# Turning the activations tile by tile between the units of the product that reads them

### What does this kernel compute?

```python
xn = _layernorm(x, axis=-1)
x = x + _L3_gnn_ref(xn, edge_index, ...) + _L3_mix_ref(xn[None], ...)[0]
x = x + _L3_ffn_ref(_layernorm(x, axis=-1)[None], ...)[0]
```

### What was edited?

A class `Flip` takes the place of the transposition stage at eight places of the code: the normalisations that enter the mixing blocks of layers 0 and 3 and the experts of layer 1, the weighted experts of layers 0 and 1, the second transposition of layer 1's mixing, the attention of layer 3, and that of layer 1's graph, which runs for two layers. It writes into the block of the product that reads the tiles. The first four row tiles are made, turned and halved as a head; each later tile of trip i + 1 is turned ahead of a unit of trip i, by the same engines as before. Row tiles have two slots of `tmp` and two PSUM banks of their own instead of four; the product keeps four banks, and two slots of `tmp` instead of four. Loops of four trips become a loop of two trips and two written-out trips. In layer 3's mixing some buffers move, and the 4 MB load of `xn_dram` and three rows are started by the flip, in the sync engine's program, instead of by the product. In layer 1's experts the flip goes beside the small product with `b2`, and the product with `w2` joins the same block. The scaled transpositions, the other normalisations and the first transposition of layer 1's mixing stay stages of their own.

```diff
+def run_trips(eng, trips, flip, trip, beside):
+    if not flip:
+        with eng.Fori(0, trips) as i:
+            trip(i, lambda j: None)
+        return
+    head, each = beside
+    head()
+    if eng is flip.k.nc.vector or eng is flip.k.nc.scalar:
+        behind(eng, (flip.k.loaded, 0))
+    if trips == 1:
+        trip(0, lambda j: [each(j, r) for r in range(RING)] if j < LOOPS - 1 else None)
+        return
+    with eng.Fori(0, LOOPS - 2) as i:
+        trip(i, lambda j: each(i, j))
+    trip(LOOPS - 2, lambda j: each(LOOPS - 2, j))
+    trip(LOOPS - 1, lambda j: None)
+class Flip:
+    def __init__(self, k, make, dst, src=None, gain=None, bias=None, turn=False, store=None, copies=(), needed=True):
+        self.k, self.make, self.dst, self.src, self.gain, self.bias = k, make, dst, src, gain, bias
+        self.store, self.needed, self.weights = store, needed, None
+        self.turn_base = k.whi.base
+        turn = WeightTurn(k) if turn else None
+        self.turn = turn
+        block = k.block
+        @block.sync
+        def _(sp):
+            self.store_tiles(sp, 0, (0, 1))
+            if turn:
+                turn.sync(sp)
+            start_copies(k, sp, copies)
+            self.store_tiles(sp, 0, (2, 3))
+        @block.scalar
+        def _(act):
+            if turn:
+                turn.scalar(act)
+            if gain is not None:
+                act.activation(k.bank[RING + 3], gain, ACT.Copy).then_inc(k.biased.sem, 1)
+        if turn:
+            turn.finish()
+        done(k, loaded=16 * len(copies), biased=int(gain is not None))
+        k.joins = True
+    def slot(self, j):
+        return self.k.tmp[:, 2 + j % 2, :]
+    def psum(self, j):
+        return self.k.bank[RING + 1 + j % 2]
+    def follows(self, i, j):
+        c, r = (i + 1, j + 1) if j < RING - 1 else (i + 2, 0)
+        return None if isinstance(c, int) and c >= LOOPS else (c, r)
+    def make_tile(self, dve, c, j):
+        k = self.k
+        if self.store is not None:
+            dve.wait_ge(k.ring[j % 2].sem, c * 32 + k.ring[j % 2].count(16 + 16 * (j // 2)))
+        if self.gain is None:
+            self.make(dve, c, j, self.slot(j), None).then_inc(k.made.sem, 1)
+            return
+        t = tile_of(c, j)
+        dve.scalar_tensor_tensor(self.slot(j), self.src[:, t, :], k.meanvar[:, t, 0:1], k.bank[RING + 3],
+                                 ALU.subtract, ALU.mult).then_inc(k.scaled.sem, 1)
+    def lower_tile(self, dve, c, j):
+        k, dst = self.k, self.dst
+        dve.wait_ge(k.flip_hi.sem, c * RING + k.flip_hi.count(j + 1))
+        dve.tensor_tensor(dst[:, KC:2 * KC, bass.ts(tile_of(c, j), P)],
+                          self.psum(j).rearrange("p (c n) -> p c n", c=KC),
+                          dst[:, 0:KC, bass.ts(tile_of(c, j), P)], ALU.subtract).then_inc(k.flip_lo.sem, 1)
+    def vector(self, dve):
+        k = self.k
+        def head():
+            if self.gain is not None:
+                dve.wait_ge(k.biased.sem, k.biased.count(0))
+            self.make_tile(dve, 0, 0)
+            self.make_tile(dve, 0, 1)
+            if self.turn:
+                self.turn_vector(dve, self.turn, self.turn_base)
+            for j in range(RING):
+                self.lower_tile(dve, 0, j)
+                if j < RING - 1:
+                    self.make_tile(dve, (j + 2) // RING, (j + 2) % RING)
+            if self.weights:
+                self.weights.vector(dve)
+        def each(i, j):
+            nxt = self.follows(i, j)
+            if nxt:
+                self.make_tile(dve, *nxt)
+            self.lower_tile(dve, i + 1, j)
+        return head, each
...
+        def upper(c, j):
+            act.wait_ge(k.flipped.sem, c * RING + k.flipped.count(j + 1))
+            act.activation(dst[:, 0:KC, bass.ts(tile_of(c, j), P)],
+                           self.psum(j).rearrange("p (c n) -> p c n", c=KC), ACT.Copy).then_inc(k.flip_hi.sem, 1)
...
+    def turns(self, pe):
+        k = self.k
+        def tile(c, j):
+            pe.wait_ge(k.made.sem, c * RING + k.made.count(j + 1))
+            if not (isinstance(c, int) and c == 0 and j < 2):
+                pe.wait_ge(k.flip_lo.sem, c * RING + k.flip_lo.count(j - 1))
+            for b in range(KC):
+                last = pe.transpose(self.psum(j)[:, b * P:(b + 1) * P], self.slot(j)[:, b * P:(b + 1) * P],
+                                    k.identf[:, :])
+            last.then_inc(k.flipped.sem, 1)
+        def head():
+            for j in range(RING):
+                tile(0, j)
+        return head, lambda i, j: tile(i + 1, j)
+    def store_tiles(self, sp, c, tiles):
+        k = self.k
+        if self.store is None:
+            return
+        for j in tiles:
+            sp.wait_ge(k.made.sem, c * RING + k.made.count(j + 1))
+            sp.dma_start(self.store(tile_of(c, j)), self.slot(j)).then_inc(k.ring[j % 2].sem, 16)
...
+            if flip and quantizes:
+                flip.stores(sp)
             if turn:
                 turn.sync(sp)
             if joins and copies:
                 behind(sp, (k.valued, RING), (k.lo, RING), (k.loaded, 0))
             start_copies(k, sp, copies)
+            if flip and not quantizes:
+                flip.stores(sp)
             if reload:
                 end_copies(k, sp, copies)
                 for sem, dst, src in reload:
@@ -393,13 +630,18 @@
         @block.tensor
         def _(pe):
             if joins:
-                behind(pe, (k.wlo, 0))
+                behind(pe, (k.wlo, 0), (k.flip_lo, 0))
                 if needs == "all":
                     behind(pe, (k.lo, RING))
-            with pe.Fori(0, trips) as i:
+            def trip(i, beside):
                 if joins and needs == "chunk":
                     pe.wait_ge(k.lo.sem, i * k.lo_step + k.lo_start + RING + k.lo_step)
                 for j in range(width):
+                    beside(j)
+                    if flip and flip.needed and (j == 0 or trips == 1):
+                        pe.wait_ge(k.flip_lo.sem, i * RING + k.flip_lo.count(RING * (j + 1)))
                     pe.wait_ge(k.valued.sem, i * width + k.valued.count(j + 1 + RING - width))
                     if pairs2:
@@ -408,16 +650,27 @@
                     if quantizes and j == 1:
                         turn.sums(pe, i)
+            run_trips(pe, trips, flip, trip, flip and flip.turns(pe))
+        if flip:
+            flip.weights = turn
...
         def value_program(eng):
             if joins:
-                behind(eng, (k.valued, RING), (k.lo, RING), (k.loaded, 0))
+                behind(eng, (k.valued, RING), (k.lo, RING))
+                if not flip:
+                    behind(eng, (k.loaded, 0))
+                if k.stored_rows and not flip:
+                    behind(eng, (k.ring[0], 16), (k.ring[1], 16))
             if needs_copies:
                 eng.wait_ge(k.loaded.sem, k.loaded.count(16 * len(copies)))
             vector = value_on == "vector"
-            with eng.Fori(0, trips) as i:
+            def trip(i, beside):
                 if quantizes and not vector:
                     turn.magnitudes(eng, i)
                 for j in range(width):
+                    beside(j)
                     if quantizes and j == 2:
                         (turn.quantize if vector else turn.upper)(eng, i)
                     if quantizes and vector and j == 3:
@@ -428,14 +681,14 @@
                         eng.wait_ge(k.aux.sem, i * width + k.aux.count(j + 1))
                     if halves:
-                        eng.wait_ge(k.lo.sem, i * width + k.lo.count(j + 1 + RING - width))
+                        eng.wait_ge(k.lo.sem, i * width + k.lo.count(j + 1 + RING - width + RING - slots))
                     sig = k.step if eng is nc.vector or value_on == "vector" else k.astep
                     def chain(ins, s, n=n, sig=sig):
                         ins.then_inc(sig.sem, 1)
                         eng.wait_ge(sig.sem, i * (width * (steps - 1)) + sig.count(j * (steps - 1) + s))
-                    value(eng, i, j, k.bank[j][0:rows_out, 0:cols_out], k.tmp[0:rows_out, j, 0:cols_out],
+                    value(eng, i, j, k.bank[j][0:rows_out, 0:cols_out], k.tmp[0:rows_out, j % slots, 0:cols_out],
                           chain).then_inc(k.valued.sem, 1)
                     if stats is not None:
                         eng.wait_ge(k.valued.sem, i * width + k.valued.count(RING + j + 1))
@@ -445,22 +698,27 @@
                 if quantizes and vector and width < 4:
                     turn.lower(eng, i)
+            run_trips(eng, trips, flip, trip, flip and (flip.vector(eng) if vector else flip.scalar(eng)))
...
+def input_norm(k, tiles, copies, beside):
     moments_stage(k, k.x, EPS, tiles=tiles)
     xn = k.ins["xn_dram"]
-    transpose_stage(k, normalise(k, k.x), k.F(0), turn=True, copies=copies,
-                    store=lambda t: xn[bass.ds(t, 1), :, :].rearrange("a p d -> p (a d)"))
```

(144 more changed lines are left out.)

76 lines of the change are left out of this document (51 added, 25 removed).

### Where does the old version spend its time?

How to read it: one execution, slowest core, us unless ns; L and a number is a source line. 1 busy time by engine, 2 the same in 40 slices (tenths; PEclk the granted TensorE clock), 3 DMA queues, 4 the chain that set the end, 5 groups by cost and what they waited for, 6 DMA issues and landing times. The chain is left out here.

```text
span 6524.6 us, 111093 instructions
## 1 busy us (share of the span) xinstructions
PE 5311.9 (81%) x31740; PEld 2831.7 (43%) x32297; DVE 4029.2 (62%) x6494; ACT 1988.1 (30%) x3450; POOL 1852.6 (28%) x1466
## 2 busy tenths in 40 slices
PE   8979599988797879986787999376879876958898
PEld 3444244444342246652324665143434664423343
DVE  7864711344347978884697888755373666463665
ACT  0142111122220058852004886202222443220221
POOL 0013212000024347743434774201313420230110
PEclk9978699988999989998998999688889998979899
DMA  1030111111113135411413452103020001201101
GB/s 38 0 152 33 56 53 48 52 50 58 45 70 102 42 81 121 107 42 52 121 47 74 107 120 50 37 13 131 13 87 24 1 0 54 74 35 58 39 18 36
DMA packets 364161, 382.25 MB, mean 59 GB/s; under 512 B 197776, under 2 KB 262992, under 8 KB 363008
## 3 DMA queue, kind: packets, MB, share of 16 engines
q1 hardware_dynamic: 364032, 380.69, 19.9%
HBM read 292.35 MB, written 79.89 MB: 57 GB/s over the span
## 5 line engine op out<-in xcount | busy, mean ns | idle before, releaser
L313 PE MATMUL banks<-weights,store 128*128 128x512 bf16 (+3 forms) x6958 | 1405.1, 356 | 158.9 <-PEq L741 36.5
L313 PE MATMUL banks<-store 128*128 128x512 bf16 (+3 forms) x5260 | 1034.6, 344 | 235.1 <-DVE moments L2785 118.8
L313 PE MATMUL banks<-store,weights 128*128 (+1 forms) x4269 | 980.1, 388 | 146.0 <-PEq L3138 78.4
L313 PEld LDWEIGHTS banks<-weights,store 128*128 (+1 forms) x7080 | 687.7, 101 | 859.2 <-issue 233.2
L525 POOL TENSOR_TENSOR store<-tmp,store 128x512 f32 (+2 forms) x412 | 467.0, 1138 | 2028.4 <-ACT store L501 1613.2
L313 PEld LDWEIGHTS banks<-store 128*128 128x128 bf16 (+2 forms) x5344 | 440.4, 99 | 803.9 <-DVE moments L2785 239.2
L3036 ACT ACTIVATE banks<-banks 128x512 f32<-128x512 f32 x1024 | 594.4, 584 | 517.4 <-PE banks L2992 516.9
L313 PEld LDWEIGHTS banks<-store,weights 128*128 128x128 bf16 x4368 | 433.3, 100 | 692.9 <-issue 184.8
L2785 DVE CUSTOM_DVE_ANT_0 store<-banks,store 128x2048 bf16<-128x2048 f32 x256 | 574.9, 2289 | 51.4 <-POOL store L2804 18.1
L2930 POOL TENSOR_TENSOR store<-store 128x512 bf16<-128x512 f32 x384 | 439.9, 1159 | 254.2 <-ACT store L3047 254.1
L3017 PE MATMUL banks<-store 128*128 128x129 bf16 x3072 | 374.1, 222 | 54.1 <-POOL store L2930 53.9
(11 more groups left out here) (374 smaller groups left out, 7095.9 us busy)
## 6 DMA issues: line engine op xcount, KB each, us to landing
store<-k_dram SPq DMA_DIRECT2D x192, 256.0 KB
store<-at_dram SPq DMA_DIRECT2D x80, 512.0 KB, 4.9
store<-xn_dram SPq DMA_DIRECT2D x9, 4096.0 KB
xn_dram<-tmp SPq DMA_DIRECT2D x128, 256.0 KB, 2.0
store<-v_dram SPq DMA_DIRECT2D x64, 512.0 KB
store<-a_dram SPq DMA_DIRECT2D x48, 512.0 KB, 4.8
store<-q_dram SPq DMA_DIRECT2D x96, 128.0 KB, 2.9
store<-q_dram SPq DMA_DIRECT2D x192, 64.0 KB
```

The lines of the kernel that those rows point to most:

```text
L313: last = pe.matmul(out, stationary, moving, start=start and n == 0, stop=stop and n == len(pairs) - 1, skip_group_check=True)
```

### How fast was the old version?

| | |
|---|---|
| median of 3 runs (range) | 6525.64 us (6510.72 to 6526.22) |
| the profiled execution, its span | 6526.43 us, 6524.6 us |
| TensorE (PE) busy | 5311.9 us, 81% |
| VectorE (DVE) busy | 4029.2 us, 62% |
| ScalarE (ACT), GpSimd (POOL) busy | 1988.1 us (30%), 1852.6 us (28%) |
| mean granted TensorE clock | 0.912 of full speed |
| transpositions (L631) | 964 matmuls, 241 row tiles |

### What was predicted before the run?

TensorE was taken to bound the products and VectorE to pace the transpositions; 115 us saved by shorter heads minus 87 for slower units gave 28 us net, so 6498 us, between 6468 and 6532.

### Did it help?

Run time stayed within half a per cent, down by 0.45%.

The kernel takes 6492.0 us (median of 6 runs, 6489.2 to 6494.9), against 6524.7 us before (6 runs, 6510.7 to 6526.2): 32.7 us less by the medians. The ratio of the means is 0.9955, with a 95% interval of 0.9942 to 0.9968, so the kernel is faster by about half a per cent.

A forecast was written before the change was run, and what follows sets the result against it.

The forecast's parts named there:

- the shorter heads: Nine moved transpositions: only four tiles stay ahead of the product, saving 11 to 15 us a site, about 115 us.
- the slower units: Products behind the heads: twelve tiles turned between units add 0.7 to 0.9 us a unit, 8.5 to 11 a site, about 87.
- the forecast's rounds: Units with row statistics: VectorE 2.3 + 0.93 = 3.23 us, TensorE 2.6 + 0.65 = 3.25, plus small waits between them.
- The heads: First four tiles ahead of each product: 7 to 8 us for a plain stage, 15 to 16 after a normalisation.
- The price of a tile on TensorE: Tiles turned between units: 0.65 us of TensorE each and a little switching.
- VectorE as the pace where statistics are taken: Products with row statistics: VectorE needs 3.23 us a unit, level with TensorE's 3.25.
- The chain of waits: In-order ScalarE and VectorE work unhidden: 1.4 us a unit instead of 0.8, about 150 in all, 6561 us; slower: chance 0.13.
- The attention's load: After layer 3's attention: VectorE's 20.49 us wait for 4 MB starts earlier, but slower units use up most of the gain.
- The stores: Heads after a normalisation: later stores queue behind the next weight's load, part of why the head takes 15 to 16 us.
- the join: Between the two blocks: 2.54 us, included in the 11 to 15 us that go from each site.

### Why the sum came out, and which of its steps missed

**The main cause.** The change made the kernel 32.7 us faster (6524.7 to 6492.0), and two things carry it. One is the 4 MB load after layer 3's attention, which starts during the transposition instead of behind it: put alone into the kernel before, it took 16.4 us off (6506.1 us), half of the gain. The other is that transposition and product share a block. At the eight other sites, the places where a transposition moved, the kernel after needs 474.5 us in sum from the end of the work ahead to the start of the last value, the kernel before 502.0. A kernel with the early load and the joined blocks, in which all 16 tiles are turned ahead of the first unit and none between units (with four slots, and the stores issued ahead of the next weight's load), needs 474.2 there, and 6479.2 us in all, 26.9 less than with the early load alone. So the turning between units, which gives the change its name, isn't what the measured gain needed. It may have an effect of its own, which the kernel after loses again: with the stores issued first and tiles still turned between units, the eight sites take 463.4 us, 10.8 less than with all tiles ahead, and in the kernel after the stores behind the load cost 11.1, so all of it. The kernels with 463.4 and 474.2 us also differ in their slots (two and four) and in where a weight is split, so the 10.8 isn't shown to be the turning's alone. All this is shown for the eight sites together. Site by site it differs: layer 1's mixing is better with tiles between the units (55.0 us against 57.2), layer 1's experts without (76.3 against 75.1), and the normalisation into layer 3's mixing without in the kernel after (62.2 against 59.5) and with them once the stores go first (55.7).

**The forecast and its sum.** It was 6498 us, 28 less, as the difference of 115 us that the shorter heads take away at nine sites and 87 that the slower units give back. From the traces the first units of the nine products start 112 us earlier in sum (10.7 to 14.5 each, from the end of the work ahead), and 75 of that are given back by the end of the products, which leaves 37 at the sites; 2.8 us are lost elsewhere. The total is close because errors in the steps balanced, which is luck: the tiles cost TensorE less than forecast, the stores behind the load cost 11.1 us that the forecast's rounds didn't have, and the attention gained more.

**The heads: right in sum, not in each kind.** Seven to 8 us were expected for a plain stage and 15 to 16 after a normalisation. Five plain ones took 7.2 to 8.0 us from the end of the work ahead, the attention's 11.3, as VectorE splits a weight there ahead of TensorE's first tile. The first normalisation took 15.9, where a tile waited 4.28 us for a store; the other two took 8.0 and 8.1, where no tile of the head waited for one. Their stages in the kernel before took only 20.2 and 21.5 us to the first unit, not the 30.2 of the first, so the 12.1 and 13.4 us saved still lie within the forecast's 11 to 15.

**The price of a tile on TensorE: mis-sized.** The forecast took 0.65 us and a little switching for the four transpositions, as the trace of the kernel before shows them in their own stage. In a stream of matmuls they add 0.44 us: layer 1's mixing goes from 2.59 to 3.03 us a unit, with TensorE never idle. The 0.65 is what a group lasts from its start to its own end, and its tail overlaps the matmuls behind it.

**VectorE as the pace where statistics are taken: right.** The forecast set 3.23 us a unit, level with TensorE. Layer 1's graph runs at 3.3 and the attention's product at 3.22, with VectorE idle only for some 0.17 us between operations that depend on each other; layer 0's experts, whose row tile costs 0.68 us to make instead of 0.42, run at 3.56. The chain of waits that would have made it slower, 1.4 us a unit more, did not form in the steady rounds: they cost 0.44 to 0.97.

**The attention's load: mis-sized.** The forecast gave this site about 3 us like the others, as the slower units would use up the load's gain. The site gained 9.3 us. The load alone gives 15.6 there by the trace, and the turning between units takes 6.3 back: with this one transposition put back as a stage and the load left early, the site took 65.9 us instead of 72.2 and the kernel 6485.6, 6.4 less than with the whole change. VectorE and ScalarE stand for up to 11.9 us for the load with 12 tiles still to do, and then do them at the price of slower units. The change puts the wait for the load ahead of these tiles, though only the value needs it; a kernel that waits only ahead of the first value and turns tiles meanwhile wasn't tried, so the loss isn't shown to be the turning's alone.

**The stores: foreseen for the head, missed for the rounds.** The sync engine issues the load of the next weight (1 MB) and then the stores of the row tiles. With two slots a tile waits for the store of the tile two before it. At the entry of layer 3's mixing that made one unit last 9.47 us instead of 3.03, and at the entry of layer 0's mixing two last 5.45 and 4.60. The wait has two parts: the tile's store was issued 5.3 us after the tile was begun (4863.69 to 4869.00), since the load stands ahead of it in the sync engine's program and waits for the split of a weight, and its slot came free 6.1 us after that, against a median of 2.0 from a store's issue to its landing. With the stores issued first the kernel took 6480.0 us, 12.0 less, and those units 3.03 to 3.25; the eight sites took 11.1 us less by the traces. The Trainium skill, "DMA: Bandwidth & Descriptors", section "Queues, rings and completion order", says that each DMA engine takes an issuing queue's descriptors in the order of its ring; the trace agrees, with the store issued at 4869.00, behind the load of 4868.25, holding its slot until 4875.14.

**What the forecast didn't price apart: the join.** It counted the 2.54 us between two blocks as a part of the shortened stage, and the clock at which a product starts not at all. Joining the blocks without any turning between units gives as much at the eight sites as the change does: 27.8 us, of which 20.5 are that the first units start earlier and 7.3 that the products behind are shorter. In layer 1's mixing the first unit then starts 2.2 us earlier, as TensorE is idle for 0.23 us between tiles and units instead of 2.54, and the product behind it takes 41.6 us to the last value instead of 43.1, as its first 3.3 us run at a granted clock of 1.00 instead of 0.53. With the tiles between the units that product starts at 0.57, behind a head at 0.68. The Trainium skill, "TensorE: Matmul & The Clock Gate", section "Part 1: The HAM clock gate", knows two clocks, 1.2 and 2.4 GHz, and by it TensorE falls to the lower when idle; the trace agrees there, with 9 matmuls in 3.3 us at the start of one product, behind 2.54 us of idle TensorE, and 16 in the other. Not every product shows it: layer 1's graph starts its product at 1.00 in the kernel before too, behind 2.36 us of idle TensorE, and takes 41.5 us to its last value before and with the join alike. What sets these two apart stays open.

**Is turning between units worth anything?** With the stores issued first the eight sites take 463.4 us with it and 474.2 without, so 10.8 us; the attention's site takes 72.0 with it and 61.2 without, so it loses as much there. The totals are level, 6480.0 and 6479.2 us. The Trainium skill, "Perfetto Trace Analysis", section "Optimization Strategy", says that interleaving stretches with different most-contended engines may help. The runs agree as far as one engine has room: the gain is largest at the router's product (33.3 against 37.8 us) and small or none where VectorE already spends 2.3 us of a 2.59 us unit on the value. A kernel that picks the better form at each site, to gain both parts, wasn't tried. Where the 2.8 us outside the sites went stays open.

### What carries over to other kernels?

When a change interleaves two stages, price three parts apart: the join (the idle time between blocks and the clock at which the next stage starts), every load that moves with it, and the interleaving, and ask of each what it gives without the others; here a kernel with the join and one load, and no interleaving, took 6479.2 us, less than the 6492.0 of the whole change. Take the price of an operation inside a stream from start to start and not from its duration alone, and add up both engines' rounds: in these runs interleaving paid where the bound engine's partner had room, not where both were nearly full. With fewer buffers, look at what stands ahead of each store in the issue order, as a buffer is free only when its store has landed.

### What did the runs show of the hardware?

Four f32 transpositions of 128 x 128 last 0.65 us as a group on their own and add 0.44 us between bf16 matmuls of 512 columns. A stretch with nothing but transpositions on TensorE, busy for 9.86 of 14.7 us, had a granted clock of 1.00, and the product behind it began at 1.00. In the kernel before the clock even rose among transpositions: after layer 3's attention TensorE had stood for 5.69 us, and of its 16 row tiles the first three ran near 1.2 GHz, the others at 2.4 GHz (stretch, us, busy us of PE, PEld, DVE, ACT, POOL, granted clock, DMA share, GB/s):

```profile
5451.40:5454.40 3.00, 2.82 (x12) 2.42 (x12) 1.65 (x5) 1.20 (x2) 0.00 (x0) 0.52 0.66 182
5454.40:5466.60 12.20, 8.47 (x52) 5.44 (x52) 12.18 (x27) 7.76 (x13) 0.00 (x0) 1.00 0.11 41
```

The Trainium skill, "TensorE: Matmul & The Clock Gate", section "Part 4: PE-mode transpose", says that the full clock doesn't engage for transpositions; here the measurement decides, and it differs. With two slots, and TensorE busy for 14.39 of 26.3 us with gaps of 1.14 us between pairs of tiles, the granted clock was 0.62, and two tiles lasted 2.05 us.
